# Statistics of the FFN steps by sums on VectorE and two full-array matmuls, in a fused FFN, attention, FFN kernel

## Chip, cores and metric

One Trainium2 chip, all 8 cores. Each core works on 4 of the 32 sequences and no core talks to another. The metric is device time in microseconds of the slowest core.

## The reference

```python
def _layernorm(x, axis=-1, eps=1e-5):
    m = jnp.mean(x, axis=axis, keepdims=True)
    v = jnp.var(x, axis=axis, keepdims=True)
    return (x - m) / jnp.sqrt(v + eps)

# FFN, D = 1024
x_prev = concat([zeros, x[:, :-1, :]], axis=1)
xr = mu_r * x + (1.0 - mu_r) * x_prev
xk = mu_k * x + (1.0 - mu_k) * x_prev
r = sigmoid(einsum('btc,dc->btd', xr, W_r))
k_act = square(relu(einsum('btc,dc->btd', xk, W_k)))
out = r * einsum('btc,dc->btd', k_act, W_v)

# x: [32, 2048, 1024] f32; attention: 16 heads of 64, gated linear recurrence
x = x + 0.5 * ffn(layernorm(x))
x = x + attention(layernorm(x))     # Wq, Wk, Wv, Wg, a layernorm of y, Wo
x = x + 0.5 * ffn(layernorm(x))
```

## The kernel before

Each core cuts its 4 sequences into 16 groups of 128 tokens, so a group is 4 x 128 = 512 columns. Channels lie on the partitions: a group's x is 8 tiles of 128 channels by 512 columns, held side by side in one buffer `xb` (128 x 4096, bf16). There are 48 steps: 0 to 15 are the first FFN over the 16 groups, 16 to 31 attention, 32 to 47 the second FFN. Results go to device memory between the three phases. Every engine has an order written out by hand, and semaphores join them; each engine issues its instructions in that order.

An FFN step on PE is 8 output tiles of 8 matmuls (128x512) for K, the same for R and the same for V: 192 matmuls, in the order K, R, V. Their results go round six PSUM banks (`FU` numbers the units, unit n uses bank n % 6), so a unit must wait until the one six before it has been evacuated (`evF`). PSUM bank 7 (`PL`) is for the statistics.

Mean and variance are over channels, that is over partitions and the 8 tiles. ScalarE squares the 8 tiles (`squares`, into `xsq`), two steps ahead and behind its sigmoids. In step i, `xstats(i + 1)` stands on PE behind the first K tile: for each of the 8 tiles, four matmuls with a 128x32 matrix of -1/1024 or 1/1024 and 256 columns each, in four column groups of the array, sum x and its squares into rows 0 to 63 and 64 to 127 of `PL` (32 equal rows for each half of the columns). ScalarE then squares the mean (`ln_square`), copies the 32 rows four times for each half to fill 128 partitions of `nm` (`ln_spread_mean`), takes the logarithm (`ln_log`) of what VectorE's `var` left and writes exp(-0.5 log) eight times to fill `rs` (`ln_spread_rstd`), between the relus. `row_ops` counts these pieces. Steps that stand in or beside attention (and steps 0 and 1) form mean and rstd as rows and spread them with matmuls (`bcast_mean`, `bcast_rstd`).

VectorE in an FFN step i (`ffn`, then `ffn_tail`, then `gates`): `mix_r` makes xr, `square_k` squares the relu output into kact, `x_centre` adds the negative mean to xb in place for step i + 1, `u_norm` multiplies by rs, `u_diff` and `mix_k` make xk of step i + 1. Then `gates`: for each of four pairs of V tiles, two `gate` operations (V times 0.5 times sigmoid, out of PSUM, freeing the bank) and a `residual` (128x1024 f32).

GpSimd issues the loads of xb: that of step i + 2 goes out when `u_norm` of step i + 1 has read each half, and at step 34 also behind the stores of attention's last results. SyncE loads and stores the residual stream.


Of the kernel before, what the change touches and what calls it, by code (L numbers as in the profile page):

```python
# [5 lines left out]
F32 = mybir.dt.float32  # L6
BF16 = mybir.dt.bfloat16
AF = mybir.ActivationFunctionType
ALU = mybir.AluOpType
# [5 lines left out]
NJ = 8  # L15
NG = 16
TW = 512
# [8 lines left out]
NSTEP = 3 * NG  # L26
A0, F2 = NG, 2 * NG
# [7 lines left out]
def lx(i):  # L35

    if i <= 17:
        return i
    return 2 * i - 18 if i <= F2 + 1 else i + 16


def ly(a):
    return 19 + 2 * a


def norm_at(N):
# [49 lines left out]
AU_LAST = [max(n for n in AU.values() if n % 3 == b) // 3 + 1 for b in range(3)]  # L96


def row_ops(L):

    return 8 if lx(2) <= L <= lx(A0) or L >= lx(F2 + 2) else 1


def rows_done(L):

    return sum(row_ops(n) for n in range(L + 1))


def by_matmul(L):

    return sum(row_ops(n) == 1 for n in range(L + 1))


def tile(j):
# [11 lines left out]
def build_program():  # L126
# [12 lines left out]
    def at(name, width, dtype, offset, parts=128):  # L139
        return nc.alloc_sbuf_tensor_at("s_" + name, [parts, width], dtype, offset=offset)  # L140
# [55 lines left out]
    onesneg = at("onesneg", 32, BF16, o + 3 * KB + 512)  # L196
    onespos = at("onespos", 32, BF16, o + 3 * KB + 576)
    msq = at("msq", HW, F32, o + 4 * KB, 64)
    kr = [at(f"kr{s}", TW, BF16, o + KB * (6 + s)) for s in range(2)]
    tr = at("tr", 2 * TW, BF16, o + 8 * KB)  # L200
    resetm = at("resetm", TW, BF16, o + 10 * KB)
# [2 lines left out]
    vecs = at("vecs", 64, F32, o + 512)  # L204
    wob = at("wob", 8, F32, o + 1152)
    betab = at("betab", 8, BF16, o + 1184)
    epsb = at("epsb", 1, F32, o + 1280, 64)
    oneb = at("oneb", 1, F32, o + 1312)
    E2 = at("E2", 2 * NJ * 8, F32, o + 1344)
    hmid = at("hmid", 256, F32, o + 1856)  # L210

    xk, kact, sg = [xk1, xk2], [kact1, kact2], [s1, s2]
    xn, yraw = [xn0, xn1], [yraw0, yraw1]
# [54 lines left out]
    v_st = sem("st_ready")  # L268
    v_hp0, v_hmid, v_hp1, v_h = sem("hp_first"), sem("h_between"), sem("hp_second"), sem("h_ready")
    v_ysq = sem("y_squares")  # L270
    s_kt = [sem(f"kT_landed_{s}") for s in range(3)]

    mur1 = lambda j: vecs[:, 32 + j:33 + j]
# [19 lines left out]
    with nc.Block() as block:  # L293
# [143 lines left out]
        def tensor(e):  # L437
# [27 lines left out]
            def xstats(i):  # L465
                stats(lx(i), xb, xsq, s_xb, 16 * (i + 1), a_xsq, NJ * i)

            def ystats(a):
                stats(ly(a), yraw[a % 2], ysq, None, 0, v_ysq, NJ * a)

            def bcast_mean(L):
                e.wait_ge(a_ems, by_matmul(L))
                e.wait_ge(v_var, L + 1)
                spread(ems).then_inc(t_fb1, 1)
# [77 lines left out]

            def ffn(i):
                nxt = i + 1 < NSTEP
                for m in range(NJ):
                    ffn_k(i, m)
                    if nxt and i != 1 and m == 0:
                        xstats(i + 1)
                for m in range(NJ):
                    ffn_r(i, m)  # L560
                    if i == 1 and m == 0:
                        xstats(i + 1)
                if i == 2:

                    e.wait_ge(s_wo_raw, 16)
                    e.wait_ge(s_betab, 1)
                    e.wait_ge(a_nm, rows_done(lx(i + 1)))
                    for m in range(NJ):
                        for k in range(NJ):
                            n = mm(PL[:, 4 * m:4 * m + 1], col(wo_raw, k, m), betab[:, k:k + 1],  # L570
                                   start=(k == 0), stop=(k == NJ - 1))
                    n.then_inc(s_wob_mm, 1)
                for m in range(NJ):
                    ffn_v(i, m)
# [197 lines left out]
        def scalar(e):  # L772
            def squares(i, j):
                if j % 4 == 0:
                    e.wait_ge(s_xb[j // 4], 16 * (i + 1))
                if j == 0 and i > 0:
                    e.wait_ge(t_stat, lx(i - 1) + 1)
                e.activation(xsq[:, tile(j)], xb[:, tile(j)], AF.Square).then_inc(a_xsq, 1)  # L778

# [25 lines left out]
            def ln_square(L):  # L805
                e.wait_ge(t_stat, L + 1)
                e.activation(msq[:, :], PL[0:64, 0:HW], AF.Square).then_inc(a_sq, 1)

            def ln_spread_mean(h):
                for q in range(4):  # L810
                    e.copy(quad(nm, q, h), PL[32 * h:32 * h + 32, 0:HW]).then_inc(a_nm, 1)

            def ln_log(L):
                e.wait_ge(v_var, L + 1)
                e.activation(msq[:, :], msq[:, :], AF.Ln, bias=epsb[:]).then_inc(a_ln, 1)
                e.wait_ge(a_ln, L + 1)

            def ln_spread_rstd(h):
                for q in range(4):
                    e.activation(quad(rs, q, h), msq[32 * h:32 * h + 32, :], AF.Exp, scale=-0.5).then_inc(a_rs, 1)  # L820

            def relu(i, m):
                F, n = fidx(i), FU[i, "K", m]
                e.wait_ge(t_k, NJ * F + m + 1)
                if NJ * F + m >= 2:
                    e.wait_ge(v_kact, NJ * F + m - 1)
                e.activation(kr[m % 2][:], P[n % 6][:, :], AF.Relu).then_inc(evF[n % 6], 1)  # L827
# [46 lines left out]
            def ffn(i):  # L874
                nxt = i + 1 < NSTEP
                L = lx(i + 1) if nxt else None
                relu(i, 0)
                if nxt:
                    e.wait_ge(v_app, 4 * (i + 1))
                    ln_square(L)  # L880
                    ln_spread_mean(0)
                relu(i, 1)
                if nxt:
                    ln_spread_mean(1)
                relu(i, 2)
                if nxt:
                    ln_log(L)
                    ln_spread_rstd(0)
                relu(i, 3)
                if nxt:  # L890
                    ln_spread_rstd(1)
                for m in range(4, NJ):
                    relu(i, m)
                for m in range(NJ):
                    sigmoid(i, m)
                if i == 2:
                    e.wait_ge(s_wob_mm, 1)
                    e.copy(wob[:], PL[:, 0:32].rearrange("p (m c) -> p m c", c=4)[:, :, 0]).then_inc(s_wob, 1)
                if i + 2 < NSTEP:
                    for j in range(NJ):  # L900
                        squares(i + 2, j)
# [118 lines left out]
        def vector(e):  # L1020
            def var(L):
                e.wait_ge(a_sq, L + 1)
                e.tensor_tensor(msq[:, :], PL[64:128, 0:HW], msq[:, :], ALU.subtract).then_inc(v_var, 1)  # L1023

            def two(buf, p):
                return buf[:, 1024 * p:1024 * p + 1024].rearrange("p (r w) -> p r w", r=2)

# [88 lines left out]
                gates(i)  # L1116

            def gates(i):
                for p in range(4):
                    gate(i, 2 * p)  # L1120
                    gate(i, 2 * p + 1)
                    residual(i, p)

            def ffn_first():
                for j in range(4):
# [33 lines left out]
            def ffn(i):  # L1159
                nxt = i + 1 < NSTEP  # L1160
                ffn_next = nxt and not is_attn(i + 1)
                for j in range(3):
                    mix_r(i, j)
                square_k(i, 0)
                mix_r(i, 3)
                mix_r(i, 4)
                if nxt:
                    var(lx(i + 1))
                square_k(i, 1)
                mix_r(i, 5)  # L1170
                square_k(i, 2)
                mix_r(i, 6)
                mix_r(i, 7)
                if ffn_next:
                    u_carry(i + 1)
                square_k(i, 3)
                if nxt:
                    x_centre(i + 1, 0)
                square_k(i, 4)
                if nxt:  # L1180
                    x_centre(i + 1, 1)
                    x_centre(i + 1, 2)
                square_k(i, 5)
                if nxt:
                    x_centre(i + 1, 3)
                square_k(i, 6)
                square_k(i, 7)
                if 3 <= i < 3 + NJ:
                    k = i - 3
                    e.wait_ge(s_wob_mm, 1)  # L1190
                    e.tensor_single_scalar(wo_raw[:, D * k:D * k + D], wo_raw[:, D * k:D * k + D],
                                           vecs[:, 16 + k:17 + k], ALU.mult).then_inc(s_wo_sc, 1)
                ffn_tail(i)
# [100 lines left out]
            def o_add(z):  # L1294
# [6 lines left out]
                e.scalar_tensor_tensor(xa[s][:], p[:, :], wob[:, m:m + 1], xa[s][:],  # L1301
                                       ALU.add, ALU.add).then_inc(ev, 1)

            e.memset(onesneg[:], -1.0 / 1024).then_inc(s_memset, 1)
            e.memset(onespos[:], 1.0 / 1024).then_inc(s_memset, 1)
            for h in range(2):
# [3 lines left out]
                e.memset(selr[h][32 * h:32 * h + 1, :], 1.0).then_inc(s_memset, 1)  # L1310
            e.memset(ems[:], 0.0).then_inc(s_memset, 1)
            e.memset(eps_[:], 0.0).then_inc(s_memset, 1)
            e.memset(epsb[:], 1e-5).then_inc(s_memset, 1)
            e.memset(oneb[:], 1.0).then_inc(s_memset, 1)
            e.memset(E2[:], 0.0).then_inc(s_memset, 1)
            e.memset(Uv[:, :, 0:2], 0.0).then_inc(s_memset, 1)
# [158 lines left out]
```

## Time and profile before

| what | value |
|---|---|
| median of 3 runs | 2689.48 us (2688.28 to 3220.84) |
| profiled execution, its own time | 2687.78 us |
| its span (slowest core, core 3) | 2686.2 us; the 8 cores 2682.4 to 2686.2 |
| granted TensorE clock, all cores | 0.999 to 1.000 |
| PE busy | 2647.7 us, 99% |
| VectorE busy | 1920.2 us, 71% |
| ScalarE busy | 1354.8 us, 50% |
| GpSimd busy | 218.0 us, 8% |

The highest of the three runs is one in which cores were disturbed; the other two and the profiled execution agree. The span runs from the first instruction to the last. Busy times of PE are of pipelined matmuls, whose ends are modelled, so the start times in a timeline are what tells the cost of a matmul.

### The profile page before, as it was taken

To read this page: it belongs to the slowest core of one execution; us is meant where nothing else is said; L and a number is where in the kernel's file an instruction comes from. 1 tells how busy PE (TensorE), PEld (TensorE's weight loads), DVE (VectorE), ACT (ScalarE), POOL (GpSimd) and SP (SyncE) were. 2 spreads that over 40 slices of the span, in tenths; PEclk is the share of its full clock that TensorE was granted. 3 is DMA by queue.
4 is the path that set the end of the run, shared out by engine and by line. 5 is a ranking of instruction groups with operands and counts; after the bars stand their busy time and mean duration, and the time that the engine had idled before them with its cause. 6 is when DMAs were issued, how large, how long until landed. Compare 5 with 4: busy or idle time off the path is not lost.

```text
span 2686.2 us, 61659 instructions; the slowest of 8 cores (2682.4 to 2686.2 us)
## 1 busy us (share of the span) xinstructions
PE 2647.7 (99%) x21644; PEld 1247.8 (46%) x21644; DVE 1920.2 (71%) x3183; ACT 1354.8 (50%) x2718; POOL 218.0 (8%) x365
## 2 busy tenths in 40 slices
PE   6999999999999999999999999999999999999998
PEld 2444444444444444444444444444444444444444
DVE  5877777777577777676777767777686777777774
ACT  4555465555454455444454544455544545555451
POOL 1000000000001111111101111111111000000000
PEclk9999999999999999999999999999999999999999
DMA  9857887774624333433333443433465555445443
GB/s 150 179 111 193 167 181 150 158 164 104 159 35 94 72 69 76 94 81 89 78 74 76 82 91 81 90 72 70 84 204 142 127 119 132 129 107 142 110 126 95
DMA packets 218443, 306.03 MB, mean 114 GB/s; under 512 B 77856, under 2 KB 127008, under 8 KB 217120
## 3 DMA queue, kind: packets, MB, share of 16 engines
q0 software_dynamic: 79632, 134.26, 26.7%
q1 hardware_dynamic: 138512, 167.81, 23.5%
q8 instruction: 184, 3.01, 0.5%
q14 instruction: 115, 0.94, 0.1%
HBM read 243.32 MB, written 109.05 MB: 131 GB/s over the span
## 4 chain that ended last, share of the span: by engine, by line
PE 97%; DVE 1%; issue 1%; ACT 1%; DMA 0%; DVEq 0%; POOL 0%; ACTq 0%; POOLq 0%
PE P L439 97%; DMA s_xb<-x 0%; DVE s_xk L1060 0%; DVE s_xr L1064 0%; DVE s_xb L1034 0%; ACT L834 0%; ACT s_s L834 0%; ACT s_xsq L778 0%; DVE s_kact L1070 0%; DVE s_d L1052 0%; ACT s_kr L827 0%; DVE s_U L1046 0%; DVE s_msq L1023 0%; DVE s_xa L1301 0%; ACT s_la L926 0%
## 5 line engine op out<-in xcount | busy, mean ns | idle before, releaser
L439 PE MATMUL P<-s_xk,s_W_wkf 128*128 128x512 bf16 x2048 | 454.6, 380 | 7.5 <-DVE s_xk L1060 7.3
L439 PE MATMUL P<-s_kact,s_W_wvf 128*128 128x512 bf16 x2048 | 447.4, 379 | 2.7 <-DVE s_tr L1080 2.6
L439 PE MATMUL P<-s_xr,s_W_wr 128*128 128x512 bf16 x2048 | 448.6, 379 | 0.6 <-DVE s_xr L1064 0.6
L827 ACT ACTIVATE s_kr<-P 128x512 bf16<-128x512 f32 x256 | 149.5, 596 | 388.5 <-PE P L439 342.3
L1080 DVE SCALAR_TENSOR_TENSOR s_tr<-P,s_s 128x512 bf16<-128x512 f32 x256 | 176.4, 692 | 197.5 <-PE P L439 187.1
L439 PEld LDWEIGHTS P<-s_kact,s_W_wvf 128*128 128x128 bf16 x2048 | 200.1, 98 | 244.4 <-issue 3.9
L439 PEld LDWEIGHTS P<-s_xk,s_W_wkf 128*128 128x128 bf16 x2048 | 198.5, 98 | 246.7 <-issue 10.9
L439 PEld LDWEIGHTS P<-s_xr,s_W_wr 128*128 128x128 bf16 x2048 | 200.1, 98 | 241.8 <-issue 1.8
L834 ACT ACTIVATE s_s<-P 128x512 bf16<-128x512 f32 x256 | 148.8, 597 | 196.4 <-PE P L439 196.0
L439 PE MATMUL P<-s_xn,s_W_wg 128*128 128x512 bf16 x1024 | 243.4, 380 | 1.1 <-issue 1.1
L439 PE MATMUL P<-s_xn,s_W_wk 128*128 128x512 bf16 x1024 | 241.9, 379 | 1.2 <-DVE s_xa L1301 1.2
L439 PE MATMUL P<-s_xn,s_W_wq 128*128 128x512 bf16 x1024 | 242.2, 379 | 0.0
L942 ACT CAST s_yraw<-P 128x512 bf16<-128x512 f32 x128 | 74.9, 585 | 319.6 <-PE P L439 319.6
L439 PE MATMUL P<-s_W_wv,s_xn 128*128 128x512 bf16 x1024 | 231.5, 379 | 0.0
L778 ACT ACTIVATE s_xsq<-s_xb 128x512 bf16<-128x512 bf16 x384 | 210.1, 615 | 41.8 <-DMA s_xb<-x 41.1
L439 PE MATMUL P<-s_yraw,s_W_wo 128*128 128x512 bf16 x1024 | 231.0, 379 | 0.0
L1200 DVE TENSOR_TENSOR_SCAN s_lam<-s_resetm,s_la 128x512 f32<-128x512 bf16 x128 | 156.6, 1223 | 97.2 <-ACT s_la L926 97.2
L1070 DVE TENSOR_TENSOR s_kact<-s_kr 128x512 bf16<-128x512 bf16 x256 | 105.1, 420 | 131.0 <-ACT s_kr L827 130.6
L377 POOL DMA_DIRECT2D s_xb<-x x96 | 71.8, 748 | 1504.9 <-DVE s_U L1046 1148.0
L1064 DVE SCALAR_TENSOR_TENSOR s_xr<-s_d,s_vecs,s_U 128x512 bf16<-128x512 bf16 x256 | 180.0, 745 | 0.0
L1060 DVE SCALAR_TENSOR_TENSOR s_xk<-s_d,s_vecs,s_U 128x512 bf16<-128x512 bf16 x256 | 172.6, 746 | 0.4
L1091 DVE TENSOR_TENSOR s_xres<-s_xres,s_tr 128x1024 f32<-128x1024 f32 x128 | 156.9, 1226 | 14.4 <-DVE s_tr L1080 1.4
(99 smaller groups left out, 3138.6 us busy)
## 6 DMA issues: line engine op xcount, KB each, us to landing
s_xres<-x SPq DMA_DIRECT2D x64, 1024.0 KB, 8.3
s_xb<-x POOLq DMA_DIRECT2D x96, 512.0 KB, 8.8
x<-s_xres SPq DMA_DIRECT2D x32, 1024.0 KB, 7.7
s_xa<-x POOLq DMA_DIRECT2D x128, 256.0 KB, 4.0
x<-s_xa POOLq DMA_DIRECT2D x128, 256.0 KB, 3.3
o<-s_xres SPq DMA_DIRECT2D x32, 1024.0 KB, 6.1
s_W_wkf<-wkf POOLq DMA_DIRECT2D x1, 2048.0 KB, 23.2
s_W_wr<-wr POOLq DMA_DIRECT2D x1, 2048.0 KB, 35.0
```

The costliest lines, as they stand in the source:

```text
L377: e.dma_start(out=xb[:, 2048 * h:2048 * h + 2048].rearrange("p (j w) -> p j w", j=4), in_=xsrc(i)[4 * h:4 * h + 4].rearrange("j p w -> p j ...
L439: return e.matmul(*args, skip_group_check=True, **kw)
L778: e.activation(xsq[:, tile(j)], xb[:, tile(j)], AF.Square).then_inc(a_xsq, 1)
L827: e.activation(kr[m % 2][:], P[n % 6][:, :], AF.Relu).then_inc(evF[n % 6], 1)
L834: e.activation(sg[phase(i)][:, tile(m)], P[n % 6][:, :], AF.Sigmoid).then_inc(evF[n % 6], 1)
L942: e.copy(bct(yraw[a % 2][:, tile(j)]), PYv[:, :, 0:256].rearrange("p c (b t) -> p b c t", b=4)).then_inc(a_y, 1)
L1060: e.scalar_tensor_tensor(bt(xk[phase(i)][:, tile(j)]), bt(dd[:, tile(j)]), muk1(j), Uv[:, 4 * j:4 * j + 4, 2:UP], ALU.mult, ALU.add).then_ ...
L1064: e.scalar_tensor_tensor(bt(xr[:, tile(j)]), bt(dd[:, tile(j)]), mur1(j), Uv[:, 4 * j:4 * j + 4, 2:UP], ALU.mult, ALU.add).then_inc(v_xr, 1)
L1070: e.tensor_tensor(kact[phase(i)][:, tile(m)], kr[m % 2][:], kr[m % 2][:], ALU.mult).then_inc(v_kact, 1)
L1080: e.scalar_tensor_tensor(tr[:, tile(m % 2)], P[n % 6][:, :], 0.5, sg[phase(i)][:, tile(m)], ALU.mult, ALU.mult).then_inc(evF[n % 6], 1)
L1091: e.tensor_tensor(x, x, tr[:], ALU.add).then_inc(v_x, 1)
L1200: e.tensor_tensor_scan(lam[:], resetm[:], la[:], 0.0, ALU.mult, ALU.add).then_inc(v_lam, 1)
```

## The change

In 28 of the FFN steps (statistics of steps 3 to 16 and 34 to 47) the 32 small matmuls go. VectorE adds the 8 tiles of xb to one (`x_sum`: 1024 columns three times, then 512) and the 8 tiles of squares to one, in place (`x_square_sum`: 2048, 1024, 512 columns). One matmul with a 128x128 matrix of -1/1024 gives the negative mean in all 128 partitions, and one with 1/1024 the mean square. The first stands ahead of K0, the second behind K1. ScalarE copies and squares the mean, VectorE subtracts, and ScalarE takes logarithm and exponential once at full width; on ScalarE all of that but the mean stands behind relu 3, and VectorE's variance moves from behind mix_r 4 to behind the third square_k.

The adds for step i + 2 stand in VectorE's `gates(i)`: the first x add ahead of gate 0, the other three behind residual 0, and one add of squares behind each of residuals 1, 2 and 3. The first waits for the first half of xb, the first add of squares for all eight squares. Step 2 keeps its 32 matmuls, and so does all of attention.

```diff
+def xsums(i):
+
+    return i - 2 if i <= A0 else i - 19
...
+def kind(L):
+
+    if L == lx(2):
+        return "rows"
+    return "sums" if lx(2) < L <= lx(A0) or L >= lx(F2 + 2) else "matmul"
...
+            def mean_of_sums(i):
+
+                L = lx(i)
+                e.wait_ge(a_rs, rows_done(L - 1))
+                e.wait_ge(v_xs, 4 * xsums(i))
+                mm(PL[:, :], allneg[:], xs[:, 0:TW], start=True, stop=True).then_inc(t_stat, 1)
+
+            def mean_of_squares(i):
+
+                L = lx(i)
+                e.wait_ge(a_nm, rows_done(L))
+                e.wait_ge(a_sq, L + 1)
+                e.wait_ge(v_xq, 3 * xsums(i))
+                mm(PL[:, :], allpos[:], xsq[:, 0:TW], start=True, stop=True).then_inc(t_sq, 1)
...
             def ffn(i):
                 nxt = i + 1 < NSTEP
+                if i == 3:
+                    e.wait_ge(s_wob, 1)
+                if nxt and i != 1:
+                    mean_of_sums(i + 1)
                 for m in range(NJ):
                     ffn_k(i, m)
-                    if nxt and i != 1 and m == 0:
-                        xstats(i + 1)
+                    if nxt and i != 1 and m == 1:
+                        mean_of_squares(i + 1)
...
@@ scalar @@
                     e.wait_ge(s_xb[j // 4], 16 * (i + 1))
-                if j == 0 and i > 0:
+                if j == 0 and i > 0 and kind(lx(i - 1)) == "sums":
+                    e.wait_ge(t_sq, by_sums(lx(i - 1)))
+                elif j == 0 and i > 0:
                     e.wait_ge(t_stat, lx(i - 1) + 1)
                 e.activation(xsq[:, tile(j)], xb[:, tile(j)], AF.Square).then_inc(a_xsq, 1)
...
+            def sums_mean(L, s_before, before):
+
+                e.wait_ge(s_before, before)
+                e.wait_ge(t_stat, L + 1)
+                e.copy(nm[:], PL[:, :]).then_inc(a_nm, 1)
+
+            def sums_square(L):
+                e.activation(msqs[:], PL[:, :], AF.Square).then_inc(a_sq, 1)
+
+            def sums_rstd(L, s_before, before):
+                e.wait_ge(v_var, L + 1)
+                e.activation(msqs[:], msqs[:], AF.Ln, bias=epsb128[:]).then_inc(a_ln, 1)
+                e.wait_ge(a_ln, L + 1)
+                e.wait_ge(s_before, before)
+                e.activation(rs[:], msqs[:], AF.Exp, scale=-0.5).then_inc(a_rs, 1)
...
+                if m == 0 and 2 <= i < NSTEP - 1 and i != F2:
+
+                    e.wait_ge(t_stat, lx(i + 1) + 1)
...
-                relu(i, 0)
                 if nxt:
-                    e.wait_ge(v_app, 4 * (i + 1))
-                    ln_square(L)
-                    ln_spread_mean(0)
-                relu(i, 1)
+                    sums_mean(L, v_cen, 4 * (i + 1))
+                    sums_square(L)
+                for m in range(4):
+                    relu(i, m)
                 if nxt:
-                    ln_spread_mean(1)
-                relu(i, 2)
-                if nxt:
-                    ln_log(L)
-                    ln_spread_rstd(0)
-                relu(i, 3)
-                if nxt:
-                    ln_spread_rstd(1)
+                    sums_rstd(L, v_app, 4 * (i + 1))
                 for m in range(4, NJ):
...
@@ vector @@
+            def var_of_sums(L):
+                e.wait_ge(t_sq, by_sums(L))
+                e.wait_ge(a_sq, L + 1)
+                e.tensor_tensor(msqs[:], PL[:, :], msqs[:], ALU.subtract).then_inc(v_var, 1)
+
+            def x_sum(i, n):
+
+                done = 4 * (xsums(i) - 1)
+                if n == 0:
+                    e.wait_ge(t_stat, lx(i - 1) + 1)
+                    e.wait_ge(s_xb[0], 16 * (i + 1))
+                    e.tensor_tensor(xs[:], xb[:, 0:1024], xb[:, 1024:2048], ALU.add).then_inc(v_xs, 1)
+                elif n < 3:
+                    e.wait_ge(s_xb[1], 16 * (i + 1))
+                    e.wait_ge(v_xs, done + n)
+                    e.tensor_tensor(xs[:], xs[:], xb[:, 1024 * n + 1024:1024 * n + 2048], ALU.add).then_inc(v_xs, 1)
+                else:
+                    e.wait_ge(v_xs, done + 3)
+                    e.tensor_tensor(xs[:, 0:512], xs[:, 0:512], xs[:, 512:1024], ALU.add).then_inc(v_xs, 1)
+
+            def x_square_sum(i, n):
+
+                if n == 0:
+                    e.wait_ge(a_xsq, NJ * (i + 1))
+                else:
+                    e.wait_ge(v_xq, 3 * (xsums(i) - 1) + n)
+                h = 2048 >> n
+                e.tensor_tensor(xsq[:, 0:h], xsq[:, 0:h], xsq[:, h:2 * h], ALU.add).then_inc(v_xq, 1)
...
+                sums = 1 <= i < A0 - 1 or F2 <= i < NSTEP - 2
+                if sums:
+                    x_sum(i + 2, 0)
                 for p in range(4):
                     gate(i, 2 * p)
                     gate(i, 2 * p + 1)
                     residual(i, p)
+                    if sums and p == 0:
+                        for n in range(1, 4):
+                            x_sum(i + 2, n)
+                    elif sums:
+                        x_square_sum(i + 2, p - 1)
...
                 mix_r(i, 4)
-                if nxt:
-                    var(lx(i + 1))
                 square_k(i, 1)
                 mix_r(i, 5)
                 square_k(i, 2)
+                if nxt:
+                    var_of_sums(lx(i + 1))
                 mix_r(i, 6)
                 mix_r(i, 7)
...
```

## Rows read from the trace of the kernel before

**Rows 1.** The page: head, PE busy, chain by engine.

```profile
span 2686.2 us, 61659 instructions; the slowest of 8 cores (2682.4 to 2686.2 us)
...
PE 2647.7 (99%) x21644; PEld 1247.8 (46%) x21644; DVE 1920.2 (71%) x3183; ACT 1354.8 (50%) x2718; POOL 218.0 (8%) x365
...
PE 97%; DVE 1%; issue 1%; ACT 1%; DMA 0%; DVEq 0%; POOL 0%; ACTq 0%; POOLq 0%
```

**Rows 2.** Groups by shape, PE: count, busy us, mean ns, idle before.

```profile
L439 PE MATMUL P<-s_xk,s_W_wkf 128*128 128x512 bf16 x2048 | 454.6, 380 | 7.5 <-DVE s_xk L1060 7.3 <-issue 0.2
...
L439 PE MATMUL P<-s_xb,s_onesneg 128*32 128x256 bf16 x768 | 62.7, 277 | 13.3 <-ACT s_xsq L778 12.0 <-issue 0.2
```

**Rows 3.** Timeline of PE, one step: start us, us, engine, operation, count.

```profile
2409.83 13.98 PE L439 MATMUL P<-s_kact,s_W_wvf 128*128 128x512 bf16 x64
2423.64 1.89 PE L439 MATMUL P<-s_xk,s_W_wkf 128*128 128x512 bf16 x8
2425.46 0.29 PE L439 MATMUL P<-s_xb,s_onesneg 128*32 128x256 bf16 x2
...
2426.66 1.68 PE L439 MATMUL P<-s_xk,s_W_wkf 128*128 128x512 bf16 x7
```

**Rows 4.** Windows view of one step: us, busy us of each engine, clock.

```profile
2409.83:2452.50 42.67, 42.67 (x225) 19.48 (x224) 31.82 (x50) 23.15 (x44) 1.48 (x2) 1.00 0.51 122
```

**Rows 5.** Timeline of VectorE, the gates of the same step, with idle before.

```profile
2411.97 0.69 DVE L1080 SCALAR_TENSOR_TENSOR s_tr<-P,s_s 128x512 bf16<-128x512 f32 x1 [3.10 <-PE P L439]
2413.56 0.69 DVE L1080 SCALAR_TENSOR_TENSOR s_tr<-P,s_s 128x512 bf16<-128x512 f32 x1 [0.90 <-PE P L439]
2414.36 1.23 DVE L1091 TENSOR_TENSOR s_xres<-s_xres,s_tr 128x1024 f32<-128x1024 f32 x1
...
2417.01 0.69 DVE L1080 SCALAR_TENSOR_TENSOR s_tr<-P,s_s 128x512 bf16<-128x512 f32 x1 [0.63 <-PE P L439]
...
2424.71 1.23 DVE L1091 TENSOR_TENSOR s_xres<-s_xres,s_tr 128x1024 f32<-128x1024 f32 x1
```

**Rows 6.** Groups by shape, VectorE.

```profile
L1080 DVE SCALAR_TENSOR_TENSOR s_tr<-P,s_s 128x512 bf16<-128x512 f32 x256 | 176.4, 692 | 197.5 <-PE P L439 187.1 <-DVE s_xres L1091 0.5
...
L1091 DVE TENSOR_TENSOR s_xres<-s_xres,s_tr 128x1024 f32<-128x1024 f32 x128 | 156.9, 1226 | 14.4 <-DVE s_tr L1080 1.4
...
L1034 DVE TENSOR_TENSOR s_xb<-s_xb,s_nm 128x1024 bf16<-128x1024 bf16 x192 | 124.2, 685 | 10.1 <-ACT s_nm L796 6.9 <-ACT s_nm L811 3.1
...
L1070 DVE TENSOR_TENSOR s_kact<-s_kr 128x512 bf16<-128x512 bf16 x256 | 105.1, 420 | 131.0 <-ACT s_kr L827 130.6
```

**Rows 7.** Timeline of ScalarE, the squares of the same step.

```profile
2410.71 4.27 ACT L778 ACTIVATE s_xsq<-s_xb 128x512 bf16<-128x512 bf16 x8
```

**Rows 8.** Timeline of VectorE and PE in step 0, gates back to back.

```profile
71.47 1.29 DVE L1080 SCALAR_TENSOR_TENSOR s_tr<-P,s_s 128x512 bf16<-128x512 f32 x2
...
72.31 3.61 PE L439 MATMUL P<-s_kact,s_W_wvf 128*128 128x512 bf16 x16 [2.62 <-DVE s_tr L1080]
72.86 1.23 DVE L1091 TENSOR_TENSOR s_xres<-s_xres,s_tr 128x1024 f32<-128x1024 f32 x1
```

**Rows 9.** Timelines of PE, VectorE and ScalarE in step 1.

```profile
105.33 13.97 PE L439 MATMUL P<-s_kact,s_W_wvf 128*128 128x512 bf16 x64
119.14 1.89 PE L439 MATMUL P<-s_xk,s_W_wkf 128*128 128x512 bf16 x8
...
113.68 1.29 DVE L1080 SCALAR_TENSOR_TENSOR s_tr<-P,s_s 128x512 bf16<-128x512 f32 x2
...
113.95 2.19 ACT L778 ACTIVATE s_xsq<-s_xb 128x512 bf16<-128x512 bf16 x4 [6.42 <-DMA s_xb<-x]
```

**Rows 10.** Timelines of PE and ScalarE in step 32.

```profile
2025.30 13.98 PE L439 MATMUL P<-s_kact,s_W_wvf 128*128 128x512 bf16 x64
...
2035.51 2.19 ACT L778 ACTIVATE s_xsq<-s_xb 128x512 bf16<-128x512 bf16 x4 [23.16 <-DMA s_xb<-x]
```

**Rows 11.** Timeline of PE in step 0, behind its longest wait.

```profile
26.65 15.93 PE L439 MATMUL P<-s_xk,s_W_wkf 128*128 128x512 bf16 x64 [7.31 <-DVE s_xk L1060]
```

More of the change, by code:

```diff
@@ L96 @@
 AU_LAST = [max(n for n in AU.values() if n % 3 == b) // 3 + 1 for b in range(3)]
+def kind(L):
+    if L == lx(2):
+        return "rows"
+    return "sums" if lx(2) < L <= lx(A0) or L >= lx(F2 + 2) else "matmul"
 def row_ops(L):
-    return 8 if lx(2) <= L <= lx(A0) or L >= lx(F2 + 2) else 1
+    return 8 if kind(L) == "rows" else 1
 def rows_done(L):
@@ L109, in by_matmul, with by_sums @@
 def by_matmul(L):
-    return sum(row_ops(n) == 1 for n in range(L + 1))
+    return sum(kind(n) == "matmul" for n in range(L + 1))
+def by_sums(L):
+    return sum(kind(n) == "sums" for n in range(L + 1))
 def tile(j):
@@ L198, in build_program @@
     msq = at("msq", HW, F32, o + 4 * KB, 64)
+    msqs = at("msqs", TW, F32, o + 4 * KB)
+    xs = at("xs", 2 * TW, BF16, o + 6 * KB)
     kr = [at(f"kr{s}", TW, BF16, o + KB * (6 + s)) for s in range(2)]
@@ L206, in build_program @@
     betab = at("betab", 8, BF16, o + 1184)
-    epsb = at("epsb", 1, F32, o + 1280, 64)
+    epsb128 = at("epsb", 1, F32, o + 1280)
+    epsb = epsb128[0:64]
     oneb = at("oneb", 1, F32, o + 1312)
@@ L210, in build_program @@
     hmid = at("hmid", 256, F32, o + 1856)
+    allneg = at("allneg", 128, BF16, o + 2880)
+    allpos = at("allpos", 128, BF16, o + 3136)
     xk, kact, sg = [xk1, xk2], [kact1, kact2], [s1, s2]
@@ L270, in build_program @@
     v_ysq = sem("y_squares")
+    v_xs, v_xq = sem("x_sums"), sem("x_square_sums")
+    t_sq = sem("mm_square_sums")
     s_kt = [sem(f"kT_landed_{s}") for s in range(3)]
@@ L566, in ffn @@
                     e.wait_ge(s_betab, 1)
-                    e.wait_ge(a_nm, rows_done(lx(i + 1)))
+                    e.wait_ge(v_var, lx(i + 1) + 1)
                     for m in range(NJ):
@@ L1302, in o_add @@
                                        ALU.add, ALU.add).then_inc(ev, 1)
+            e.memset(allneg[:], -1.0 / 1024)
+            e.memset(allpos[:], 1.0 / 1024)
             e.memset(onesneg[:], -1.0 / 1024).then_inc(s_memset, 1)
@@ L1312, in vector @@
             e.memset(eps_[:], 0.0).then_inc(s_memset, 1)
-            e.memset(epsb[:], 1e-5).then_inc(s_memset, 1)
+            e.memset(epsb128[:], 1e-5).then_inc(s_memset, 1)
             e.memset(oneb[:], 1.0).then_inc(s_memset, 1)
```

## Prediction

> **What bounds the kernel now.** I read the page first. TensorE (PE) is busy 99% of the span and carries 97% of the chain that ended last [rows 1]; VectorE is busy 71% and ScalarE 50%. So time leaves the kernel only where PE gets less to do, and time comes in wherever PE has to wait for something new. The span of the profiled execution is 2686.2 us; its run took 2687.78, and the median shown is 2689.48, 3.3 us above the span. I make the sum against the span and add 3.3 at the end.
>
> Next come PE's groups by shape: 2048 matmuls for each large weight and 768 small ones each for x and for its squares [rows 2]. Their mean durations overlap, so a price must come from starts. PE's timeline of one FFN step shows 64 matmuls of the V product from 2409.83, the first K group at 2423.64, the small ones at 2425.46 and the K matmuls again at 2426.66 [rows 3]. V to K is 13.81 us for 64, so a full matmul costs 0.216 us. K's first eight would end their turn at 2423.64 + 8 x 0.216 = 2425.37; the next starts at 2426.66. The statistics slot thus costs about 1.29 here. The period of a step says nearly the same: 42.67 us [rows 4] less 192 x 0.216 = 41.45 leaves 1.22. I take 1.24. Within the step PE has no idle time.
>
> Last, VectorE's timeline of the same V phase [rows 5]. Each pair is gate, gate, residual, and the only free time is 0.63 to 0.64 us before each second gate, plus 3.10 us before the first gate. The reader should see that VectorE at 71% has almost no room exactly where the change puts its work.
>
> **The change part by part.** 28 FFN steps (sums for steps 3 to 16 and 34 to 47) go over to the new way.
>
> *Removed on PE:* the slot of 32 small matmuls, 1.24 us. *Added:* two 128x512 matmuls, 2 x 0.216 = 0.43. Gain 0.81 per step, 28 x 0.81 = 22.7 us. This is the most the change can give, 0.8% of the time.
>
> *ScalarE:* four-fold spreads of 32-row pieces (eight copies, eight exponentials) become one copy, one square, one logarithm and one exponential of full width. ScalarE loses work; it is not on the path. Relu 4 now stands behind the whole rstd, which stands behind VectorE's variance after kact 2. Counting from the end of the sums, that is some 8 us, which still ends before K7, and rstd is there well before u_norm. The last relu comes about 2 us sooner after K7 than now, so u_norm and the reload of xb start a little sooner. Price nothing.
>
> *Added on VectorE:* in gates, one add of x (1024 columns) ahead of gate 0, then two of 1024 and one of 512 behind residual 0, and adds of squares of 2048, 1024 and 512 behind residuals 1, 2, 3. A bf16 SBUF tensor_tensor takes 0.685 for 1024 and 0.420 for 512 [rows 6], so 0.155 + 0.265 per 512, which gives 1.22 for 2048 (not shown before; the bounds are two of 1024, 1.37, and 2.3 if it ran at the rate of the f32 residual, 1.226 per 1024). I take 1.22. In all 4.8 us more per step.
>
> The first add is hidden: mix_k leaves 3.10 us before gate 0 [rows 5] and the squares of the tile show that it has landed (ScalarE runs all eight without a pause at 2410.71, before gate 0 at 2411.97) [rows 7]. The others are not. From gate 1 on, VectorE runs without a pause up to the last add of squares, and PE's second new matmul, after K1, waits for that. So I lay both chains side by side.
>
> VectorE's chain: 7 gates x 0.692 = 4.84, 4 residuals x 1.226 = 4.90, x adds 0.685 x 2 + 0.420 = 1.79, square adds 1.22 + 0.685 + 0.42 = 2.33; together 13.86. Spaces between instructions come from a place where the gates already run back to back [rows 8]: two gates span 1.29, so an independent successor starts 0.09 before its predecessor ends; the residual, which needs both gates, starts 0.10 after. The chain has 6 dependent steps (four gate to residual, two x add to x add), +0.60, and 10 independent ones, -0.83. Result 13.63 us from the start of gate 1. Gate 1 starts 2413.56 - 2409.83 = 3.73 after V's first matmul. PE resumed 0.15 after the gate that it waited for (71.47 + 0.69 to 72.31) [rows 8]. Release: 3.73 + 13.63 + 0.15 = 17.51 us after V began.
>
> PE's chain: 64 V matmuls, the mean matmul, 16 of K: 81 x 0.216 = 17.49. Release and arrival fall together. The stall is 0.02 by this count; I take 0.05, since jitter only costs. In the 26 regular steps that is 1.3 us. All of the gates' room is then spent, and each 0.1 us more on VectorE costs 2.6 us in the kernel. Banks stay free in time: K0 needs gate 2 (ends 8.3 us after V's start), and K starts at 13.8. Mix_r, now about 1.3 us later, has over 3 us before R.
>
> *Two steps are different.* There the xb tile lands late, and the first add stands ahead of gate 0, so all gates wait for the DMA.
> Step 1: V starts at 105.33, and the first half of xb lands at 113.95 (ScalarE's squares begin) [rows 9]. Add, then gate 0 at 114.55, gate 1 at 115.15. Gate 2 ends 4.53 after gate 1 begins, 119.68; with 0.15 that is 119.83, and K0 wants its bank at 119.14 + 0.22 = 119.36: stall 0.47. PE reaches the squares' matmul at 123.29; VectorE releases it at 115.15 + 13.63 + 0.15 = 128.93: stall 5.64. Together 6.1.
> Step 32 (the first FFN step behind attention): V starts at 2025.30, xb lands at 2035.5 [rows 10]. Gate 0 ends at 36.8 and V6 wants its bank at 35.67: stall 1.28. Gate 1 starts at 36.7, gate 2 ends at 41.23: K0 stalls 0.76. The squares: arrival 44.84, release 50.48: 5.64. Together 7.7.
> Both are lost for good, as PE has no slack to make up: 13.8 us.
>
> *PE after such a stall.* Behind an idle stretch of 7.31 us 64 matmuls took 15.93 us [rows 11] against 13.98 at full pace [rows 3]; eight of them would be at the 1.2 GHz level to lose 1.95. The granted clock in the profile's rows stays 1.00 there, so the pace has to be read from starts. Behind an idle 2.62 us there was no loss (16 in 3.61) [rows 8]. 5.64 lies nearer to 7.31, so 1.95 twice, 3.9 us (bounds 0 and 3.9).
> The Trainium skill (TensorE: Matmul & The Clock Gate, "What's actually happening") has the clock fall to half when the engine has sat idle and come back once it has been kept busy; by it two stalls of this length cost something each, and by the 2.62 us row alone nothing. The trace agrees at 7.31 us.
>
> Sum: 2686.2 - 22.7 + 1.3 + 13.8 + 3.9 = 2682.5 span; + 3.3 = 2685.8, say 2686 us.
>
> **The rivals.**
> (a) *All of the gain arrives, 2668 us*: the waits for the landing and for the last add cost nothing in the two late steps. For it: 17.7 us of my sum sit in two steps. Against: both landings are in the trace behind the point at which gate 0 ran. Sum without them: 2685.8 - 17.7 = 2668. In between lie milder versions.
> (b) *VectorE's chain is somewhat longer*, by 0.5 us per step (the 2048 add at 1.37, spaces of zero for some pairs, a semaphore round trip): 26 x 0.5 = 13, so 2699; 1 us would give 2712.
> (c) *Every VectorE instruction waits for its predecessor to finish*: ten spaces go from -0.08 to +0.10, 1.8 us per step, 26 x 1.8 = 47: 2733. The rows speak against it: two gates span 1.29, not 1.48.
> The Trainium skill (VectorE: DVE Perf Modes, "The DRAIN you can't avoid") says that the next operation does not start until the pipe is empty; the overlap of 0.09 in rows 8 does not agree with that.
> (d) *The other side, slower by over 2%:* the adds, reading and writing the same tile, run at the rate of the f32 residual, 1.226 per 1024. Then behind gate 1 the three of 1024 cost 0.54 more each, the two of 512 0.27 each and the one of 2048 1.08: 3.2 us per step, 26 x 3.2 = 84, and about 2 x 3.2 in the late steps: 2776 us. It decides from a stall of 2.2 us per step up. Against it: x_centre works in place in bf16 at 0.685.
> (e) *The new matmuls don't replace the slot*, each costing a whole latency of 0.38 and a gap: gain 0.48 instead of 0.81, 9 us less: 2695. Full-size matmuls in the timeline follow at 0.216 across banks, so I count this into the range only.
>
> **How the numbers follow.** My forecast (late steps 14 to 18, regular stall 0 to 0.3, with (e)) has 0.62 and spans about 2678 to 2696. (a) and milder versions, 0.12. (b) 0.15. (c) 0.07. (d) 0.04. The range 2672 to 2706 holds the forecast, most of the milder half of (a) and of (b), and leaves out (c), (d) and the ends, some 0.2. A measurement of this kernel tells about 2% from no change, 54 us. Faster by that would need more than the 22.7 us there are: 0.01. Slower by it needs (d) or a worse (c): 0.04. Within 2%: 0.95.
>
> **What would show it.** In a regular step: the squares' matmul starts about 17.5 us after V, with an idle time before it of nearly none, and the step's period is about 41.9 instead of 42.67. Step 1 and step 32: VectorE idle before the first x add until the DMA lands, then PE idle some 5.6 us behind K1, and matmuls at 0.43 us behind it. VectorE's groups: 128x2048 at 1.22. I am wrong if that idle time before the squares' matmul is some tenths or more in all steps (then (b) or (c)), if the adds take 1.2 per 1024 (d), or if the two late steps show no gap (a).

## The result, and the profile after

| | before | after |
|---|---|---|
| median, 15 runs each | 2688.25 us | 2682.70 us |
| ratio to before | 1 | 0.9978, 95% interval 0.9969 to 0.9986 |
| profiled run, its time | 2687.78 us | 2682.10 us |
| its span, slowest core | 2686.2 us (core 3) | 2680.6 us (core 4) |
| PE busy | 2647.7 us | 2632.1 us |
| VectorE busy | 1920.2 us | 2027.6 us |
| ScalarE busy | 1354.8 us | 1221.8 us |

The change gained 5.5 us, 0.2%; forecast were 2686 us and a gain of 3.7 on the span. In some runs of the kernels here, before and after among them, cores show a lower granted clock and take longer; ratios, and the times of the experiments, leave those runs out unless something else is said.

The page of the kernel after, its head and the chain, against [rows 1]:

```profile
span 2680.6 us, 59814 instructions; the slowest of 8 cores (2675.6 to 2680.6 us)
...
PE 2632.1 (98%) x20804; PEld 1233.3 (46%) x20804; DVE 2027.6 (76%) x3381; ACT 1221.8 (46%) x2326; POOL 218.0 (8%) x365
...
PE 96%; DVE 1%; DMA 1%; issue 1%; ACT 0%; POOL 0%; DVEq 0%; ACTq 0%; POOLq 0%
```

PE is still the bound, with 15.6 us less busy time. The gain is smaller than that because waits came in. Here is who PE waited for (us in total, times, longest):

```profile
PE P L463 <- ACT s_xsq L823: 11.3, 2, 8.8
PE P L463 <- DVE s_xsq L1108: 11.2, 5, 5.3
PE P L463 <- DMA s_W_wkf<-wkf: 7.0, 1, 7.0
PE P L463 <- DVE s_tr L1165: 3.9, 3, 2.4
```

The second line is new: L1108 is the adds of squares. Twice 5.34 us of the 11.2 are two single waits; the other 26 steps share the remaining half microsecond. The 7.0 us wait for a weight is at the start of the kernel, where before waited 7.31 us for xk [rows 11].

A regular step, the counterpart of [rows 3] and [rows 4]: timeline of PE, then the windows view from V to V.

```profile
2408.81 13.98 PE L463 MATMUL P<-s_kact,s_W_wvf 128*128 128x512 bf16 x64
2422.62 0.38 PE L463 MATMUL P<-s_xs,s_allneg 128*128 128x512 bf16 x1
2422.84 3.62 PE L463 MATMUL P<-s_xk,s_W_wkf 128*128 128x512 bf16 x16
2426.30 0.38 PE L463 MATMUL P<-s_xsq,s_allpos 128*128 128x512 bf16 x1
2426.51 10.52 PE L463 MATMUL P<-s_xk,s_W_wkf 128*128 128x512 bf16 x48
```

```profile
2408.81:2450.69 41.88, 41.88 (x196) 18.98 (x195) 35.61 (x57) 18.37 (x30) 1.48 (x2) 1.00 0.49 126
```

The new matmuls take 0.22 and 0.21 of the sequence, the period falls from 42.67 to 41.88, and there is no wait: 2426.30 is 17.49 us behind V's start. VectorE is busy 35.61 us of it, against 31.82.

VectorE in the same step, the counterpart of [rows 5]:

```profile
2406.63 0.69 DVE L1092 TENSOR_TENSOR s_xs<-s_xb 128x1024 bf16<-128x1024 bf16 x1
2410.95 0.69 DVE L1165 SCALAR_TENSOR_TENSOR s_tr<-P,s_s 128x512 bf16<-128x512 f32 x1 [3.64 <-PE P L463]
2412.54 0.69 DVE L1165 SCALAR_TENSOR_TENSOR s_tr<-P,s_s 128x512 bf16<-128x512 f32 x1 [0.90 <-PE P L463]
2413.34 1.23 DVE L1176 TENSOR_TENSOR s_xres<-s_xres,s_tr 128x1024 f32<-128x1024 f32 x1
2414.48 1.48 DVE L1096 TENSOR_TENSOR s_xs<-s_xs,s_xb 128x1024 bf16<-128x1024 bf16 x2
2416.07 0.42 DVE L1099 TENSOR_TENSOR s_xs<-s_xs 128x512 bf16<-128x512 bf16 x1
2416.41 1.28 DVE L1165 SCALAR_TENSOR_TENSOR s_tr<-P,s_s 128x512 bf16<-128x512 f32 x2
2417.80 1.23 DVE L1176 TENSOR_TENSOR s_xres<-s_xres,s_tr 128x1024 f32<-128x1024 f32 x1
2418.94 1.22 DVE L1108 TENSOR_TENSOR s_xsq<-s_xsq 128x2048 bf16<-128x2048 bf16 x1
...
2425.74 0.42 DVE L1108 TENSOR_TENSOR s_xsq<-s_xsq 128x512 bf16<-128x512 bf16 x1
```

The first add (L1092) runs 2.2 us ahead of V and holds nothing. From gate 1 to the end of the last add VectorE never pauses: 2412.54 to 2426.16 is 13.62 us, and 0.15 later it would be 2426.31, where PE arrives at 2426.30. The two chains end within a hundredth of a microsecond.

Step 32, whose V began at 2021.49 (its counterpart before is in [rows 10]). VectorE and PE:

```profile
2031.75 0.69 DVE L1092 TENSOR_TENSOR s_xs<-s_xb 128x1024 bf16<-128x1024 bf16 x1 [9.17 <-DMA s_xb<-x]
...
2032.36 1.28 DVE L1165 SCALAR_TENSOR_TENSOR s_tr<-P,s_s 128x512 bf16<-128x512 f32 x2
...
2033.19 3.61 PE L463 MATMUL P<-s_kact,s_W_wvf 128*128 128x512 bf16 x16 [1.17 <-DVE s_tr L1165]
...
2037.04 0.38 PE L463 MATMUL P<-s_xs,s_allneg 128*128 128x512 bf16 x1 [0.24 <-DVE s_xs L1099]
...
2037.75 3.61 PE L463 MATMUL P<-s_xk,s_W_wkf 128*128 128x512 bf16 x16 [0.33 <-DVE s_tr L1165]
...
2046.70 0.59 PE L463 MATMUL P<-s_xsq,s_allpos 128*128 128x512 bf16 x1 [5.34 <-DVE s_xsq L1108]
...
2047.09 12.73 PE L463 MATMUL P<-s_xk,s_W_wkf 128*128 128x512 bf16 x48
```

VectorE waits 9.17 us for the DMA with all its gates queued behind the add; PE then waits at V6, at the mean, at K0 and 5.34 us at the squares. The idle times of such rows count from a matmul's modelled end, 0.16 after the next could have started (0.38 less 0.22), so from start to start the waits are 1.33, 0.40, 0.49 and 5.50: 7.7 us. From the squares' matmul at 2046.70 to R at 2059.65 are 12.95 us for 49 matmuls where 10.58 would do, a loss of 2.4.

Step 1, whose V began at 105.85 [rows 9]. VectorE, ScalarE and PE:

```profile
108.78 5.39 DVE L1145 SCALAR_TENSOR_TENSOR s_xk<-s_d,s_vecs,s_U 128x512 bf16<-128x512 bf16 x8
112.90 2.19 ACT L823 ACTIVATE s_xsq<-s_xb 128x512 bf16<-128x512 bf16 x4 [4.85 <-DMA s_xb<-x]
114.09 0.68 DVE L1092 TENSOR_TENSOR s_xs<-s_xb 128x1024 bf16<-128x1024 bf16 x1
114.80 1.29 DVE L1165 SCALAR_TENSOR_TENSOR s_tr<-P,s_s 128x512 bf16<-128x512 f32 x2
...
129.16 0.58 PE L463 MATMUL P<-s_xsq,s_allpos 128*128 128x512 bf16 x1 [5.34 <-DVE s_xsq L1108]
```

The first half of the tile is there at 112.90, when ScalarE squares it, but VectorE is busy with mix_k until 114.17; the add follows it without idle time, as it does on all eight cores. So in step 1 the gates are late because VectorE itself is late, not because of the DMA. PE's waits there are 0.33 and 5.50 from start to start, and the loss behind them is 2.0 (12.58 us from 129.16 to 141.74 for 49 matmuls). The windows view of step 1, the gap and what follows it, shows the pace; the column before the last two is the granted clock:

```profile
123.70:129.10 5.40, 0.12 (x1) 0.00 (x0) 5.19 (x8) 0.60 (x1) 0.00 (x0) 0.75 0.38 135
129.20:133.20 4.00, 4.00 (x10) 1.46 (x11) 4.00 (x8) 0.00 (x0) 0.00 (x0) 0.50 0.91 257
133.20:141.70 8.50, 8.50 (x40) 3.81 (x39) 6.40 (x14) 5.40 (x8) 0.00 (x0) 1.00 0.94 227
```

The clock is 0.50, which is 1.2 GHz, for 4.0 us behind the gap, and 1.00, 2.4 GHz, from then on.

### The profile page after: what moved, and what is told of

Same layout as the page of the kernel before. It is cut to its first block, busy times and chain, and to the rows that moved or that the text cites. A ratio compares the mean times of both kernels' runs of the same rounds, so it can differ in the third digit from the quotient of the medians.

```text
span 2680.6 us, 59814 instructions; the slowest of 8 cores (2675.6 to 2680.6 us)
## 1 busy us (share of the span) xinstructions
PE 2632.1 (98%) x20804; PEld 1233.3 (46%) x20804; DVE 2027.6 (76%) x3381; ACT 1221.8 (46%) x2326; POOL 218.0 (8%) x365
## 4 chain that ended last, share of the span: by engine, by line
PE 96%; DVE 1%; DMA 1%; issue 1%; ACT 0%; POOL 0%; DVEq 0%; ACTq 0%; POOLq 0%
PE P L463 96%; DMA s_W_wkf<-wkf 1%; DVE s_tr L1165 0%; DVE s_xk L1145 0%; DVE s_xr L1149 0%; ACT s_kr L891 0%; DVE s_xsq L1108 0%; DVE s_xres L1176 0%; DVE s_kact L1155 0%; POOL s_xb L401 0%; DVE s_xa L1395 0%; ACT s_la L982 0%; DVE s_xs L1096 0%; DVE s_lam L1294 0%; ACT s_la L980 0%
## 5 line engine op out<-in xcount | busy, mean ns | idle before, releaser
L1165 DVE SCALAR_TENSOR_TENSOR s_tr<-P,s_s 128x512 bf16<-128x512 f32 x256 | 167.8, 686 | 138.4 <-PE P L463 137.0
L463 PEld LDWEIGHTS P<-s_xn,s_W_wk 128*128 128x128 bf16 x1024 | 100.1, 98 | 122.3 <-issue 1.7
```

What stands on the lines that cost most here:

```text
L463: return e.matmul(*args, skip_group_check=True, **kw)
L1165: e.scalar_tensor_tensor(tr[:, tile(m % 2)], P[n % 6][:, :], 0.5, sg[phase(i)][:, tile(m)], ALU.mult, ALU.mult).then_inc(evF[n % 6], 1)
```

## The experiments

Times are medians, compared with the 2682.7 of the changed kernel; before stood at 2687.9 to 2688.2 in each set. The theory: regular steps gain 0.81 us each with VectorE's chain and PE's way exactly in balance, and the two steps whose gates start late (1 and 32) lose 13.5 us in waits and 4.4 in a slow restart. (The first expectation has 12.5 for the waits; the idle times as the rows print them come to 12.6. The expectations call both steps late-landing ones; only step 32 is.)

**The two late steps without sums.** In `kind`, `L in (lx(2), lx(3), lx(F2 + 2))` gives "rows", and PE, ScalarE and VectorE follow the old order in these steps.

```diff
-    if L == lx(2):
+    if L in (lx(2), lx(3), lx(F2 + 2)):
         return "rows"
```

> Statistics of steps 3 and 34 go back to the 32 small matmuls; the other 26 keep the sums. Theory: the two steps whose xb lands late cost 12.5 us of waits (5.34 twice, 1.17, 0.3 and 0.2) and 4.4 us of PE at the 1.2 GHz level; without them, and with 2 x 0.81 given back, 2682.7 - 16.9 + 1.6 = 2667 us, 0.992 of before. Rival: those waits would only move elsewhere, since the tile lands late anyway: 2681 to 2684.

Measured 2667.4 and 2669.8 us, middle 2668.6, ratio to before 0.9927 (0.9908 to 0.9947). 14 us come back, 5 either way by that interval, where 17.9 - 1.6 = 16.3 was the trace's sum: the two steps cost about what it says, and the rival's 2681 or more is excluded.

**No adds.**

```diff
-                sums = 1 <= i < A0 - 1 or F2 <= i < NSTEP - 2
+                sums = False
-                mm(PL[:, :], allneg[:], xs[:, 0:TW], ...)
+                mm(PL[:, :], allneg[:], xb[:, 0:TW], ...)
```

> VectorE's seven adds per step are left out, so the two matmuls read tile 0 of x and of its squares alone (with 1/128 for 1/1024; the statistics are those of 128 channels). Theory: nothing holds PE in the 28 steps, and the gain is the matmuls' 0.81 each: before less 22.7, 2665.5 us. Rival: the new slot with its two changes of weights gives less than 0.81 on its own, say 0.5 each, 2674.

The two matmuls here wait for the first half of xb and for ScalarE's squares instead of the sums. Measured 2664.1 us, ratio 0.9911 (0.9894 to 0.9928): 24.0 us below before, where 22.7 was the full gain of the matmuls. What the changed kernel lacks against it, 18.5 us, comes with VectorE's adds and their places.

**The removed slot alone.** Of the kernel before, four small matmuls of the 32 are left.

```diff
-                for j in range(NJ):
+                for j in range(NJ - 1 if few else 0, NJ):
```

> The kernel before, but in the 28 steps only the four small matmuls of tile 7 are left of the 32 (with 1/128 for 1/1024, so the statistics are those of 128 channels). It prices the removed slot by itself. Theory: the slot costs 1.24 us, of which four matmuls and the change of array shape keep about 0.3: 28 x 0.94 = 26 us, 2662 us. Rival: the cost of the slot lies in entering and leaving it, not in its matmuls, so most of it stays: 2675 or more.

Measured 2661.4 us, ratio 0.9900 (0.9882 to 0.9917), 26.5 us below before. PE's timeline of one step of it:

```profile
2402.63 1.89 PE L441 MATMUL P<-s_xk,s_W_wkf 128*128 128x512 bf16 x8
2404.45 0.29 PE L441 MATMUL P<-s_xb,s_oneg 128*32 128x256 bf16 x2
2404.46 0.29 PE L441 MATMUL P<-s_xsq,s_opos 128*32 128x256 bf16 x2
2404.68 12.26 PE L441 MATMUL P<-s_xk,s_W_wkf 128*128 128x512 bf16 x56
```

2402.63 + 1.73 = 2404.36, so the slot is down to 0.32. Of the 1.24 us, 0.92 was in 28 small matmuls (0.13 for the four of a tile), so the cost lies in the matmuls and not in entering and leaving the slot. The two full ones, 0.43 together, replace all of it.

**The squares' matmul behind K3.**

```diff
-                    if nxt and i != 1 and m == 1:
+                    if nxt and i != 1 and m == 3:
```

> The squares' matmul moves from behind K1 to behind K3, 3.46 us later on PE. Theory: in the two late steps the 5.34 us waits shrink to 1.9 each and the slow restart goes, as after the 2.6 us gap: 2682.7 - 6.9 - 4.4 = 2671.4 us; the regular steps gain at most 0.5 in all. Rival: what waits for the variance (mix_r 6, rstd, relu 4) becomes late and holds R: 2680 or more.

Measured 2671.0 us, ratio 0.9935 (0.9915 to 0.9954). Step 32 of its trace:

```profile
2028.47 3.61 PE L463 MATMUL P<-s_kact,s_W_wvf 128*128 128x512 bf16 x16 [0.59 <-DVE s_tr L1165]
...
2041.99 0.38 PE L463 MATMUL P<-s_xsq,s_allpos 128*128 128x512 bf16 x1 [1.78 <-DVE s_xsq L1108]
2042.20 7.07 PE L463 MATMUL P<-s_xk,s_W_wkf 128*128 128x512 bf16 x31
```

The wait shrank as forecast, and behind 1.78 us of idling PE ran at full pace (32 matmuls from 2042.20 to R at 2049.11, 0.216 each). So with the gap cut from 5.34 to 1.78 us the slow restart is gone.

**Two more adds**, behind the square adds of residuals 1 and 2, with the matmul behind K1:

```diff
                         x_square_sum(i + 2, p - 1)
+                        if p < 3:
+                            e.tensor_tensor(spare[:], rs[:], rs[:], ALU.add)
```

> Two more adds of 512 columns into a spare tile, behind the adds of squares of residuals 1 and 2. Theory: VectorE's chain from gate 1 and PE's way to the squares' matmul are equally long, so each 0.34 us more (0.42 less the overlap of 0.08) is paid in all 28 steps: 28 x 0.68 = 19 us, 2702 us. Rival: the balance is looser than the trace shows and much of it is hidden: under 2690.

The time was 2728 us or more in all four runs, ratio 1.0153 (1.0136 to 1.0170), above both expectations. That ratio contains a lowered clock on six cores, so the cores are compared one by one:

```profile
core 0: 2698.1 us, clock 0.996
core 1: 2694.4 us, clock 0.997
core 2: 2727.1 us, clock 0.985
```

Cores 0 and 1, with the same clock as in the changed kernel, are 18.7 and 18.6 us above their times there (2679.4 and 2675.8), where 19 was expected. On core 1 the squares' adds hold PE for 26.4 us in 28 waits, up to 6.0: less 12 for steps 1 and 32, 0.55 in each regular step, 0.71 from start to start. The six others took 23 to 33 us more than these two, at a mean clock of 0.985 or 0.986; core 2's is 0.81 from 200 to 300 us. What lowered it is open. So the balance is shown on cores 0 and 1 alone.

**The same two adds with the matmul behind K3.**

> Two more adds of 512 columns in each step (0.68 us more on VectorE), with the squares' matmul behind K3. Theory: what the two adds cost depends on where the matmul stands; behind K3 the 26 regular steps have 3.4 us in hand and pay nothing, the late ones 0.68 each: 2671.1 + 1.4 = 2672.5 us. Rival: they cost their time wherever the matmul stands, since VectorE is short of time: 2690.

One run counts, 2672.67 us, so there is no interval. Its profiled span was 2671.1, against 2669.6 with the matmul behind K3 alone: 1.5 us for the same adds that cost 19 behind K1. The price of work on VectorE depends on where its consumer stands.

**The first add behind residual 0**, matmul behind K1:

```diff
-                if sums:
-                    x_sum(i + 2, 0)
...
-                        for n in range(1, 4):
+                        for n in range(4):
```

> The first add of x moves from ahead of gate 0 to behind residual 0; the squares' matmul stays behind K1. Theory: in the regular steps the add leaves the free time ahead of gate 0 and enters the stretch that is full, 0.6 us each plus some 0.1 for the restart: 26 x 0.7 = 18 us; in step 32 the gates no longer wait for the landing, which saves about 2.5 (V's waits of 1.17 and 0.6 among it), while the wait for the squares stays near 5.2: 2698 us on cores whose granted clock stays at 1.0. Rival: the first add's wait for the landing is what the two late steps cost, so it falls by 10 or more: about 2673.

Measured 2702.5 us (2702.3 to 2703.2), ratio 1.0054 (1.0034 to 1.0074), slower than before the change. One add of 0.69 us, moved by one gate pair, costs 20 us. Core 0's waits of PE (28 for the squares, 26 of them 0.67 us on average):

```profile
PE P L463 <- DVE s_xsq L1108: 28.0, 28, 5.3
...
PE P L463 <- DVE s_xs L1099: 1.2, 1, 1.2
```

I was 4 us low. A wait of 0.67 costs 0.83 from start to start, not 0.7: 3.4 us more over 26 steps. And in step 32 V6 no longer waits (1.33 less), but the mean's matmul now waits 1.39 for the sums of x instead of 0.40, and the waits at K0 and at the squares stay: 0.3 saved, not 2.5. (Both together are more than the 4; core 0 is 21.4 us above its time in the changed kernel, the medians differ by 19.9.) The rival falls: the place of the add's wait for the DMA, ahead of the gates, is not what steps 1 and 32 cost. Their 5.34 us waits are the same with it behind residual 0.

**Both moved; and then behind K4.**

> Both moves: first add behind residual 0, squares' matmul behind K3. Theory: the 0.6 us of the regular steps fit in the 3.46 us gained, the late steps keep a wait of 1.8 to 1.9 us each and no slow restart: 2671.1 less 1.9 (V6 and K0 of step 32 wait no more) = 2669 us. Rival: the 0.6 us are paid as in the kernel with the first move alone: 2685.

> As with both moves, but the squares' matmul behind K4, another 1.73 us later. Theory: the waits of the late steps fall to 0.1 each, 2669 - 3.5 = 2665.5 us, which is before less the whole 22.7. Rival: VectorE's variance, now waiting for the matmul with mix_r 6 and 7 behind it, delays R or the next reload of xb: 2669 or more.

Behind K3: 2670.3 us (2669.9 to 2670.9), ratio 0.9934 (0.9914 to 0.9953). Moving the first add, 20 us behind K1, is free here; it gains 0.8 us at most, where 2 was expected. Behind K4: 2667.3 us (2666.2 to 2668.0), ratio 0.9922 (0.9899 to 0.9944). In its trace no wait for the squares is left; this is step 32:

```profile
2029.24 0.38 PE L463 MATMUL P<-s_xs,s_allneg 128*128 128x512 bf16 x1 [0.27 <-DVE s_xs L1099]
2029.95 8.90 PE L463 MATMUL P<-s_xk,s_W_wkf 128*128 128x512 bf16 x40 [0.33 <-DVE s_tr L1165]
2038.90 0.38 PE L463 MATMUL P<-s_xsq,s_allpos 128*128 128x512 bf16 x1
```

This version beats both kernels, by 21 us or 0.8% against before, and keeps every term of the change. It lies 1.8 us above what was expected; 0.9 of it are the two waits shown (0.27 and 0.33, each 0.16 more from start to start).

**ScalarE's load given back.**

```diff
                     sums_square(L)
+                    for n in range(8):
+                        e.copy(spare[:], nm[:])    # each behind the one before
```

> ScalarE gets back about the work that the change took from it: eight copies of nm (128x512 bf16) into a spare tile behind the square of the mean, some 4.7 us per step. Theory: ScalarE is off the path, so its relief brought nothing and the copies cost at most 2 us in all (relu 0 some 4 us later, with K6 and R still later): 2683 to 2685. Rival: part of the gain came from ScalarE's shorter work, so at least 5 us are lost: 2688 or more.

The ratio, 1.0032 (0.9989 to 1.0076), contains runs with two cores at a clock of 0.985 and settles nothing. The three runs with all cores at 0.996 or more took 2681.9 to 2682.6 us, the time of the changed kernel and a little less than expected. In the profile, cores 2 to 7, with 0.996 to 0.998, took 2674.7 to 2680.1 us, against 2675.6 to 2680.6 there. The copies are there:

```profile
L950 ACT COPY s_spare<-s_nm 128x512 bf16<-128x512 bf16 x224 | 138.4, 618 | 17.9 <-ACT s_spare L950 1.1
```

138 us of ScalarE's time, as much as the change took away, cost nothing. ScalarE's relief was no part of the gain.

## Why the prediction was right, and where it was off

The time, 2682.7, lies in the range and the gain has the forecast sign. Against the sum:

| term | forecast | measured |
|---|---|---|
| removed slot | 1.24 | 1.24; 0.32 with four of its 32 matmuls |
| two full matmuls | 0.43 | 0.43 |
| VectorE chain, gate 1 to last add | 13.63 | 13.62 |
| add of 2048 columns | 1.22 | 1.219 |
| wait in 26 regular steps | 1.3 in all | at most 0.5 in all |
| waits of step 1 | 0.47 and 5.64 | 0.33 and 5.50 |
| waits of step 32 | 1.28, 0.76, 5.64 | 1.33, 0.89 (0.40 and 0.49), 5.50 |
| slow restart | 1.95 twice | 2.0 and 2.4 |
| span | -3.7 | -5.6 |

Most of the mechanism held. Three terms of the sum were off in size, and one of its reasons was wrong. The 0.05 us per regular step was an allowance for jitter that hardly shows (1.3 forecast, 0.3 taken here). The waits of the two late steps came to 13.5, not 13.8. The slow restart was sized by step 0 at 1.95 each and came to 4.4 in all, not 3.9, which lies outside the bounds of 0 and 3.9 that the prediction gave it. (Its "eight" matmuls at the 1.2 GHz level should have been nine: 1.95 / 0.216.) By these rows the span should have changed by -22.7 + 0.3 + 13.5 + 4.4 = -4.5 us. The remaining microsecond is not the change's: the traced core of before spends 1306.5 us from its first attention matmul to V of step 32, the traced core after 1305.1, in code that is the same. 1306.5 is the exception: the seven other cores of before and all eight of after take 1304.7 to 1305.5. And the traced core after starts V of step 1 0.5 us later. -4.5 - 1.4 + 0.5 = -5.4, against -5.6. The median that I started from, 2689.48 of 3 runs, became 2688.25 with 15; that is 1.2 of the 3.3 us between forecast and result.

*The reason that was wrong.* In step 1 the prediction has all gates wait for the DMA, and as a sign VectorE idle before the first add. It was not idle. The tile had landed at 112.90 and mix_k ended at 114.17. VectorE was behind before the change too. [rows 9] has gate 0 at 113.68, 8.35 us after V's start, where a regular step has 2.14 [rows 5], and the row ahead of it is mix_k:

```profile
108.26 5.38 DVE L1060 SCALAR_TENSOR_TENSOR s_xk<-s_d,s_vecs,s_U 128x512 bf16<-128x512 bf16 x8
```

That the cost came out nearly right is luck: the landing at 113.95, which the prediction counted from, stood 0.3 us behind the end of mix_k at 113.64. After the change gate 0 came 8.95 us behind V's start against a forecast of 9.22, and by these 0.27 us the two waits of step 1 together came out shorter. In step 32 the reason holds: VectorE sat idle 9.17 us for the DMA. The prediction also has no wait at the mean's matmul there, which took 0.40 of the 0.89 ahead of K0.

*Step by step.* That ScalarE's relief is worth nothing held. That VectorE has no room left behind gate 1 held to the hundredth, and the experiments with more work there (19 us for 0.68 more per step) and with the first add moved (20 us) show that it is an edge, not slack. That the first add ahead of gate 0 is hidden held in the regular steps. In four of them it waited for the landing (3.8 to 4.7 us of idle VectorE on the traced core), and almost none of it reached PE.

*The rivals.* (a), no loss in the late steps, falls: 14 us come back when they return to the old way. (b), a longer chain, falls at 13.62. (c), every instruction waiting for the one before, falls: starts 2413.34, 2414.48 and 2416.41, 2417.80 show successors 0.09 ahead of the end where nothing binds them, and 0.11 behind it where something does. The Trainium skill (VectorE: DVE Perf Modes, "The DRAIN you can't avoid") has the next operation wait until the pipe is empty, but adds that one that is not held starts earlier; the overlap of 0.09 agrees with that second sentence, which the prediction left out. (d), adds at the f32 rate, falls: 684 and 1219 ns. (e), a costlier new slot, falls: 2422.62 to 2422.84.

*Where the expected gain went.* The full gain is 22.7 us. 13.5 went into waits of two steps, 4.4 into PE's restart, and the experiments account for both: 14 back with the two steps restored, 11.6 with the matmul two tiles later, and 2667.3 us with it behind K4 and the first add moved.

## What to carry to other kernels

When work moves from the bounding engine to one that is 71% busy, the average says nothing; lay the helper's chain and the bounding engine's way side by side from a common event, instruction by instruction, with the gaps read from a place where the helper already runs back to back. Here they ended within 0.02 us of each other, and with the first add moved, where the consumer stood (behind K1 or K4) was worth 35 us (2702 against 2667). And look at the few steps that are not like the rest: in two of 28 the gates began 9 and 11 us after V instead of 2, once because VectorE was behind and once because a DMA was, and the same adds cost 18 us there and almost nothing in the others. Taking the wait for the DMA from ahead of the gates did not help; moving the consumer did.

## What was not expected of the hardware

A PE gap of 5.34 us was followed by some 4 us at a granted clock of 0.50 (the rows of step 1 above; in step 32 it is 0.51 from 2046.7 to 2051.6), so that each long wait cost 2.0 and 2.4 us again, some 40% on top of it. Behind gaps of 1.78 and 2.62 us [rows 8] nothing was lost. PE's weight loads show the same pace, 0.43 us from start to start:

```profile
130.82 0.15 PEld L463 LDWEIGHTS P<-s_xk,s_W_wkf 128*128 128x128 bf16 x1 [0.28 <-issue]
...
131.67 0.15 PEld L463 LDWEIGHTS P<-s_xk,s_W_wkf 128*128 128x128 bf16 x1 [0.28 <-issue]
```

Those two are two matmuls apart. The Trainium skill (TensorE: Matmul & The Clock Gate, "What's actually happening") has the clock at half after idling and full once the engine has been busy; the trace agrees. That it would cost something was in the forecast; what was new is that the granted clock shows it here, while it read 1.00 behind the gap of step 0, where the matmuls were just as slow [rows 11].
